# Attention scores read from 32 rows of queries and keys instead of 128 masked rows

**Profiler page.** The page is one execution under the profiler, slowest core; times in us unless marked ns, Lnnn a source line. Parts: engine busy times, 40 slices in busy tenths (PEclk is TensorE's granted clock), DMA queues, the critical chain, the costliest instruction groups (busy, mean ns, idle before and its releaser), DMA issues.

```text
span 257.5 us, 7051 instructions
## 1 busy us (share of the span) xinstructions
PE 168.2 (65%) x2312; PEld 130.3 (51%) x2312; DVE 167.3 (65%) x641; ACT 95.3 (37%) x222; POOL 132.9 (52%) x280
## 2 busy tenths in 40 slices
PE   0125555555555555549899999998664998996700
PEld 0124444444444444437456676675553477884600
DVE  0586666666666666664899999999565865552200
ACT  3930000000000000005989999999713213554300
POOL 3353333333333333358849897766530067888884
PEclk9999999999999999999999999999655799999965
DMA  7872341000000000000000000000000216234433
GB/s 186 278 331 37 36 36 26 0 0 0 0 0 0 0 0 0 0 1 0 3 3 0 3 0 3 0 4 1 0 3 0 82 31 132 44 42 43 42 31 31
DMA packets 10526, 9.18 MB, mean 36 GB/s; under 512 B 1312, under 2 KB 10016, under 8 KB 10256
## 3 DMA queue, kind: packets, MB, share of 16 engines
q1 hardware_dynamic: 6832, 6.51, 9.6%
q0 software_dynamic: 2640, 1.98, 6.6%
q10 hardware_dynamic: 1040, 0.52, 0.7%
HBM read 6.97 MB, written 3.02 MB: 39 GB/s over the span
## 4 chain that ended last, share of the span: by engine, by line
issue 31%; PE 28%; POOL 22%; DVE 10%; POOLq 3%; DMA 2%; ACT 2%; SPq 1%; ACTq 0%; DVEq 0%
PE bank L649 10%; POOL out_dram L487 9%; PE bank L660 4%; POOL u_diff L402 3%; POOL u_now L400 3%; POOL u_diff L404 2%; POOL block_rows L477 2%; PE bank L675 2%; POOL u_prev L405 2%; DMA modT_sb<-modT_dram 2%; DVE neg_max L909 2%; PE bank L625 1%; PE bank L699 1%; PE bank L764 1%; DVE shifted L916 1%
## 5 line engine op out<-in xcount | busy, mean ns | idle before, releaser
L466 POOL TENSOR_TENSOR probsT<-probsT 128x512 f16<-128x512 f32 x32 | 37.1, 1162 | 15.5 <-ACT probsT L316 15.3
L610 PE MATMUL bank<-inv,kr 128*128 128x1 bf16 (+1 forms) x744 | 24.8, 167 | 29.3 <-DVE inv L863 23.8
L610 PEld LDWEIGHTS bank<-inv,kr 128*128 128x128 bf16 x744 | 22.2, 104 | 31.9 <-DVE inv L863 26.3
L520 ACT ACTIVATE diag<-ident,kept 128x128 f32<-128x128 f32 x4 | 1.3, 389 | 98.4 <-DVE kept L884 98.4
L400 POOL TENSOR_TENSOR u_now<-r_sb,inv 128x8 f32<-128x8 f32 x31 | 7.2, 231 | 55.2 <-DVE inv L863 53.9
L316 ACT ACTIVATE probsT<-bank 128x512 f16<-128x512 f32 x64 | 34.7, 605 | 0.0
L649 PE MATMUL bank<-kT_head,qT_group 128*128 128x512 f32 x64 | 34.1, 617 | 0.8 <-DVE shifted L916 0.7
L487 POOL DMA_INDIRECT out_dram<-block_out,scatter_index x15 | 23.5, 1569 | 4.6 <-issue 4.6
L660 PEld LDWEIGHTS bank<-ident,probs 128*128 128x128 f32 x128 | 15.7, 141 | 18.0 <-ACT probs L545 9.1
L855 DVE TENSOR_REDUCE sums<-bank 128x8 f32<-128x24 f32 x62 | 11.3, 182 | 20.3 <-PE bank L610 20.3
L610 PE MATMUL bank<-inv,kcT 128*128 128x1 bf16 (+1 forms) x744 | 24.2, 166 | 0.0
(11 more groups left out here) (187 smaller groups left out, 351.9 us busy)
## 6 DMA issues: line engine op xcount, KB each, us to landing
gu_sb<-gate_up_dram SPq DMA_DIRECT2D x1, 2304.0 KB, 10.2
down_sb<-down_dram SPq DMA_DIRECT2D x1, 1152.0 KB, 12.5
out_dram<-zero_row_dram SPq DMA_DIRECT2D x1, 960.0 KB, 36.8
token_rows_dram<-rows SPq DMA_DIRECT2D x2, 258.0 KB, 3.5
xT_sb<-xT_dram ACTq DMA_DIRECT2D x1, 512.0 KB, 5.1
x_sb<-x_dram SPq DMA_DIRECT2D x2, 256.0 KB, 4.7
out_dram<-y_sb SPq DMA_DIRECT2D x2, 256.0 KB, 2.5
block_rows<-token_rows_dram,gather_index POOLq DMA_INDIRECT x15, 3.1
```

The source lines that it names most:

```text
L466: g.tensor_tensor(probsT16[:, t % RING, 1], probsT[:, t % RING], probsT16[:, t % RING, 0], ALU.subtract).then_inc(split_done, 1)
L610: last = mm(out[:, PARTS * b:PARTS * b + PARTS - k], upper(matrix[:, k, b, :]), upper(inv[:, side, 0:PARTS - k, b:b + 1]).rearrange("p k b ...
```

**Starting point.**

| what | value |
|---|---|
| time, median of 3 runs | 259.94 us (259.74 to 260.22) |
| span of the profiled execution | 257.5 us |
| TensorE busy (matmul) | 168.2 us, 65% |
| TensorE busy (weight loads) | 130.3 us, 51% |
| VectorE busy | 167.3 us, 65% |
| ScalarE busy | 95.3 us, 37% |
| GpSimd busy | 132.9 us, 52% |
| score matmuls, line 649 | 64 instructions, 34.1 us busy |

**Task.**

```python
HEAD_NUM = 16
hd = D // H                        # 128 // 16 = 8
def proj(W, b):
    return (x @ W.T + b).reshape(B, S, H, hd).transpose(0, 2, 1, 3)
Q, K, V = (proj(Wq, bq), proj(Wk, bk), proj(Wv, bv))
scale = 1.0 / jnp.sqrt(jnp.float32(hd))
scores = jnp.einsum('bhqd,bhkd->bhqk', Q, K) * scale
attn = jax.nn.softmax(scores, axis=-1)
out = jnp.einsum('bhqk,bhkd->bhqd', attn, V)
out = out.transpose(0, 2, 1, 3).reshape(B, S, D)
return out @ Wo.T + bo
```

**Change tried.** The queries are kept once, unmasked, in `qT_sb`, with one activation for each half, a scalar scale and one bias column. The score matmul reads only the 32 partitions of its group from both operands. The masks `quadrant` and the three GpSimd instructions that build them are gone. The keys stay as they were.

```diff
--- before.py
+++ after.py
@@ -69,8 +69,7 @@
         head_of = sb("head_of", [P, H])
         quad = sb("quad", [P, HG])
         quad_sums = sb("quad_sums", [P, 2 * HG])
-        quadrant = sb("quadrant", [P, G])
-        bias_q = sb("bias_q", [P, G])
+        bias_q = sb("bias_q", [P, 1])
         bias_k = sb("bias_k", [P, HG])
         tri = sb("tri", [P, P], BF16)
         order = sb("order", [P, E])
@@ -109,7 +108,7 @@
         table_probe = sb("table_probe", [P, 1])
         vcol = sb("vcol", [P, B])
         planT = sb("planT", [P, B, P])
-        qT_group = sb("qT_group", [P, G, B, P])
+        qT_sb = sb("qT_sb", [P, B, P])
         kT_head = sb("kT_head", [P, HG, B, P])
         kT_rest = diag[:, 0:HB]
         v9 = sb("v9", [P, PARTS, B, H, HD + 1])
@@ -368,22 +367,15 @@
             g.affine_select(out=head_of[:], in_=head_of[:], compare_op=ALU.is_ge, fill=0.0, base=HD - 1,
                             pattern=[[HD, H]], channel_multiplier=-1).then_inc(const2_made, 1)
 
-            g.memset(quadrant[:], float(HD) ** -0.5).then_inc(mask_step, 1)
-            pool.wait_ge(mask_step, 1)
-            g.affine_select(out=quadrant[:], in_=quadrant[:], compare_op=ALU.is_ge, fill=0.0, base=0,
-                            pattern=[[-HD * HG, G]], channel_multiplier=1).then_inc(mask_step, 1)
-            pool.wait_ge(mask_step, 2)
-            g.affine_select(out=quadrant[:], in_=quadrant[:], compare_op=ALU.is_ge, fill=0.0, base=HD * HG - 1,
-                            pattern=[[HD * HG, G]], channel_multiplier=-1).then_inc(mask_step, 1)
             pool.wait_ge(const2_made, 1)
             g.tensor_tensor(quad_sums[:], head_of[:, 0:2 * HG], head_of[:, 2 * HG:4 * HG], ALU.add
                             ).then_inc(mask_step, 1)
-            pool.wait_ge(mask_step, 4)
+            pool.wait_ge(mask_step, 1)
             g.tensor_tensor(quad[:], quad_sums[:, 0:HG], quad_sums[:, HG:2 * HG], ALU.add).then_inc(mask_step, 1)
-            pool.wait_ge(mask_step, 5)
+            pool.wait_ge(mask_step, 2)
             base = 5
             pool.wait_ge(small_in, 16 * N_SMALL)
-            g.tensor_scalar(bias_q[:], quadrant[:], cols[:, 0:1], None, ALU.mult).then_inc(bias_made, 1)
+            g.tensor_scalar(bias_q[:], cols[:, 0:1], float(HD) ** -0.5, None, ALU.mult).then_inc(bias_made, 1)
             g.tensor_scalar(bias_k[:], quad[:], cols[:, 1:2], None, ALU.mult).then_inc(bias_made, 1)
 
             g.tensor_scalar(mod_sq[:], modT_sb[:], float(P) ** -0.5, None, ALU.mult).then_inc(pool_step, 1)
@@ -529,9 +521,8 @@
             act.wait_ge(bias_made, 2)
             for half in range(2):
                 act.wait_ge(proj_mm, 3 * half + 1)
-                for q in range(G):
-                    nc.scalar.activation(qT_group[:, q, HB * half:HB * half + HB, :], bank[2 * half][:], ACT.Identity,
-                                         bias=bias_q[:, q:q + 1], scale=quadrant[:, q:q + 1]).then_inc(qk_act, 1)
+                nc.scalar.activation(qT_sb[:, HB * half:HB * half + HB, :], bank[2 * half][:], ACT.Identity,
+                                     bias=bias_q[:], scale=float(HD) ** -0.5).then_inc(qk_act, 1)
                 act.wait_ge(proj_mm, 3 * half + 3)
                 act.wait_ge(const2_made, 3)
                 copy_v(half)
@@ -639,19 +630,20 @@
             def scores(t):
                 b, q = divmod(t, G)
                 if t == 0:
-                    pe.wait_ge(qk_act, G)
+                    pe.wait_ge(qk_act, 1)
                     pe.wait_ge(k_dve, HG)
                 if t == HB * G:
-                    pe.wait_ge(qk_act, 2 * G)
+                    pe.wait_ge(qk_act, 2)
                     pe.wait_ge(k_pool, HG)
                 if t >= 2:
                     pe.wait_ge(shift_done, t - 1)
-                mm(bank[t % 2][:], qT_group[:, q, b, :], kT_head[:, :, b, :], start=True, stop=True).then_inc(s_mm, 1)
+                group = slice(HD * HG * q, HD * HG * q + HD * HG)
+                mm(bank[t % 2][:], qT_sb[group, b, :], kT_head[group, :, b, :], start=True, stop=True).then_inc(s_mm, 1)
 
             def transposes(t):
                 pe.wait_ge(prob_done, t + 1)
                 if t == 0:
-                    pe.wait_ge(qk_act, 2 * G)
+                    pe.wait_ge(qk_act, 2)
                 elif t == 1:
                     pe.wait_ge(k_rest, 1)
                 if t >= 2:
```

**Predicted.** The prediction took TensorE's chain (1.58 us a group) and VectorE (busy 9.45 of 10 us) to bound the attention loop together. It summed 259.94 - 0 +/- 0.5, slightly lower, to 259.8 us, range 258.2 to 261.5 us.

**Effect.** Run time went up by 19.9%.

The changed kernel took 311.86 us (median of 4 runs, 311.09 to 312.33) against 260.08 us before: ratio 1.199, 95% interval 1.197 to 1.201. It is 51.8 us slower. The spans of the profiled executions differ by as much, 309.3 against 257.5 us.

What follows compares the result with a forecast made beforehand.

Steps and rivals of the forecast that it cites:

- The step that failed: Score matmul in the attention loop: contracted rows fall from 128 to 32, duration stays; 0.03 us in half of 32 groups, 0.5 us either way.
- strongest way to the other side: Attention loop: quarter-row array gets half the clock, about 1.2 us more a group, 32 times, some 298 us; slower overall 0.29.
- The changes of height: Attention loop, TensorE: milder slower case, changing tile height costs 0.1 us a group, half hidden, giving 261.5 us; slower overall 0.29.
- The prologue: Before the first score: six fewer ScalarE query activations free about 4.2 us, but beside the path, so 0 gain.
- The bar on a gain: Attention loop: VectorE is idle only 0.55 us in 10, so at most about 2.5 us gain over 45 us.

**Why the prediction was wrong.**

Predicted were 259.8 us, in a range from 258.2 to 261.5 us; measured were 311.86 us.

The main cause of the measured outcome: with score matmuls of 32 rows in every step, TensorE is granted half its clock. It falls from 1.00 to 0.50 between 130 and 135 us and stays there through the attention loop, and a step takes 3.25 us instead of 1.58. With all 128 rows read and everything else of the change kept, the kernel took 260.16 us (ratio 1.0005) at a clock of 1.00.

- **The step that failed** is the one that said that fewer contracted rows leave the duration of a step as it is, but for 0.03 us in half of the 32 steps. A step grew by 1.67 us. As to one instruction it is right: at the upper clock the shortest 32-row score instruction took 587 ns, against 592 before. The Trainium skill, TensorE: Matmul & The Clock Gate, Why this matters for your kernels, has the same rule, that a single matmul of 32 rows takes the time of one of 128; the 587 ns agree. What it left out are two things around the instruction.
- **The clock, about 44 us.** The prediction named this as its strongest way to the other side and priced it at 298 us, but went against it: it took the clock of 1.00 that the loop had with 128-row scores as given for 32-row ones. Three runs tie the fall to long 32-row scores in one step after another. With 32 rows in steps 8 to 15 alone the clock fell within those steps and came back during the first 128-row score behind them; with 32 rows in every second step it stayed at 1.00; and with a 32-row matmul of only 8 columns ahead of each 128-row score it stayed at 1.00 too. The clock's part is what is left of 51.8 us when the 7.6 us below are taken off, 44.2 us. The step lengths say about the same: in 28 steps the score took 2.00 us, and such a step is 3.25 - 1.83 = 1.42 us longer than one with the switches alone, 40 us in all; the other matmuls of the loop, slowed as well (0.61 instead of 0.32 us for one), bring some 4 us more. The prediction's 1.2 us a step was low twice: the clock alone cost 1.42 us, and the switches came on top.
- **The changes of height, about 8 us.** The score reads 32 or 64 rows of the array and the transposes around it 128, so each step changes the height twice. The prediction had 0.03 us in half of the steps, at worst 0.1 us half hidden, 1.6 us in all. Measured at the upper clock with 64-row scores, the kernel took 267.69 us, 7.6 more: the score takes 1.05 us on the chain instead of 0.86 to 0.95, and the transposes behind it 0.59 instead of 0.44, because their first weight load no longer starts ahead of them. With 65 rows, which don't fit half the height, it took 260.00 us and the steps had their old lengths. The Trainium skill, TensorEngine Tiling (Array Packing), Key Properties, says that changing the tiling mode drains TensorE; the step from 64 to 65 rows agrees, with 0.25 us for the two changes in a step.
- **The prologue was right.** The six activations that go away were put at 0, because the first score waits for TensorE's projections and VectorE's keys, and the first exponential for VectorE. With single queries and all 128 rows read the kernel took 260.16 us, against 260.12 us. The first score did start later in the changed kernel, at 126.48 instead of 125.81 us, but it also did, at 126.38 us, in a run whose prologue was that of the kernel before.
- **The bar on a gain was beside the point.** VectorE's 0.55 us of idle time in 10 limits what a faster TensorE brings; it says nothing of a slower one. TensorE filled 10.00 of 10 us, so there was no slack there for any loss. Its 2.5 us were reckoned over 45 us; over the loop's 54 us they are 3.0 us, which changes nothing.
- **What stays open.** It isn't shown whether the rows read, or the quarters of the array switched in, are what counts for the clock: 65 rows held it in ten executions of ten, 64 rows in three of four, and no run told the two apart. The fourth execution with 64 rows took 311.91 us at a mean clock of 0.777, as the changed kernel does, so 64 rows can lose the clock too; what decides it between executions of one kernel is not known.

**What to carry to other kernels.**

Reading fewer rows in a float32 matmul that stands alone among 128-row ones saved no time here: an instruction of 512 columns took 587 ns with 32 rows and 592 with 128. The changes of tile height cost on both sides (7.6 us over 32 steps), and zeros in the full height were free. Before shrinking a matmul that fills most of TensorE's time, count the clock as something that can be lost: here the loop had 1.00 with 128-row scores and 0.50 with 32-row ones in every step. After such a change look at the granted clock by window before looking at any instruction, and at several executions, as with 64 rows one of four lost the clock.

**What was not expected of the hardware.**

- TensorE was busy 10.00 us of 10 from 145 to 155 us and was granted 0.50, in a stretch where it has 1.00 with 128-row scores, at the same 10.00 us. The Trainium skill, TensorE: Matmul & The Clock Gate, What's actually happening, says that the clock is set by how busy TensorE has lately been; the busy time of the records doesn't tell these two stretches apart, and the granted clock does.
- The fall comes late and the return soon. With 32 rows in steps 8 to 15 alone the first such score started at 138.41 us and the lengths had doubled at 149.09 us, while the first 128-row score behind them started at 157.59 us and the matmuls behind it, at 159.44 us, already had the fast length. The delay of the fall isn't fixed: with 32 rows in every step the first score started at 126.48 us and the one at 132.55 us was slow.
- A 32-row matmul of 8 columns cost 0.31 us on TensorE's chain, more than a third of a score of 512 columns (0.86 us), and the 128-row score behind it 0.1 to 0.2 us more.
- A matmul of 65 rows costs what one of 128 does, and the transposes' first weight load runs ahead again (it starts at 151.46 us, their first matmul at 151.89 us), while with 64 rows the matmul and the transposes behind it cost 0.25 us more.
